# A two-layer graph network on one core: sorts of stage one spread over whole groups, one-hots of the source sum 256 wide

### What does this kernel compute?

```python
def _L0_gnn_ref(features, row, col, edge_weight):        # stage one
    gathered = features[col] * edge_weight[:, None]
    return jax.ops.segment_sum(gathered, row, num_segments=12500)

def _L1_gnn_ref(x, edge_src, edge_dst, edge_sh, edge_scalars, fc_w1, fc_w2):   # stage two
    h = jax.nn.relu(edge_scalars @ (fc_w1 / np.sqrt(8))) * np.sqrt(2.0)
    w = (h @ (fc_w2 / np.sqrt(256))).reshape(E, 4, 8, 8)
    ...                                                   # per-edge products of x[edge_src], edge_sh and w
    return jax.ops.segment_sum(edge_features, edge_dst, num_segments=12500) * (1.0 / np.sqrt(E / N))

x = _layernorm(x + _L0_gnn_ref(x, src, dst, edge_weight))         # row=src, col=dst
x = _layernorm(x + _L1_gnn_ref(x, src, dst, edge_attr_4, edge_attr_8, fc_w1, fc_w2))
```

### What was edited?

The group sizes become 32, 44, 60, 64, 64, 64, and `WIN0` becomes 256. Groups 0 and 1 are now added in two halves of the partitions a block (`unit` 2). The steps of each sort are laid by an estimated cost over the whole group before it. Tasks of the group's sort and of the hybrid sort alternate one by one within a step. In the first group ScalarE makes the one-hots of the even blocks and VectorE those of the odd ones. The steps of the hybrid sort and of the hybrid blocks are chosen from an estimated load of VectorE; most hybrid blocks fall into the last group.

```diff
-SIZES = (32, 48, 62, 62, 62, 62)
+SIZES = (32, 44, 60, 64, 64, 64)
-WIN0 = 320
+WIN0 = 256
 def unit(g):
-    return 2 if cols_of(g) == P else 4
+    return 2 if g < 2 else 4
+def cost(name):
+    return 0.5 if is_exchange(name) else 0.9 if is_fold(name) else 0.3
 def sort_steps(g):
-    steps = SIZES[g - 1] if g else SIZES[0]
-    for limit in range(3, 9):
-        step, j, load = {}, 0, 0
-        for n in sort_names(g):
-            if is_fold(n) or load == limit:
-                j, load = j + 1, 0
-            step[n] = j
-            load += is_exchange(n)
-        if j < steps - LEAD and (g > 1 or limit == 8):
-            return step
+    if g == 0:
+        return prologue_steps()
+    names, steps = sort_names(g), SIZES[g - 1] - LEAD
+    total = sum(map(cost, names))
+    step, j, done = {}, -1, 0.0
+    for n in names:
+        level = int(done * steps / total)
+        j = max(level, j + 1) if is_fold(n) else max(level, j)
+        step[n] = j
+        done += cost(n)
+    return step
-HBEGIN = 84
...
-HREADY = max(HSTEP.values()) + 3
-SPREAD = NA - SIZES[-1]
-HTAKES = list(range(HREADY, SPREAD, 4))
-HTAKES += [SPREAD + (NA - 4 - SPREAD) * n // (HB - len(HTAKES)) for n in range(HB - len(HTAKES))]
+def vector_load(i):
+    g = group_of(i)
+    load = 0.8 + 0.67 * (made(i + 1) - made(i)) + (0 if by_scalar(i) else 1.1) + 0.2
+    if g + 1 < GROUPS:
+        load += sum(cost(n) for n, j in SORT_STEP[g + 1].items() if j == i - BEGIN[g])
+    return load
+def by_scalar(i):
+    return i < SIZES[0] and i % 2 == 0
+HSTART = SIZES[0] + 8
+HCOST, HSORT = 4.0, 1.15
+def hybrid_steps(level):
+    step, i, free, last = {}, HSTART, 0.0, None
+    for n in HNAMES:
+        c = HSORT if is_exchange(n) else 2 * cost(n)
+        while free <= 0 or (is_fold(n) and last == i):
+            i += 1
+            free = min(free, 1.0) + level - vector_load(i)
+        step[n] = i
+        last = i
+        free -= c
+    takes, free = [], 0.0
+    for i in range(last + 3, NA - 3):
+        free = min(free + level - vector_load(i), HCOST)
+        if free >= HCOST / 2 and len(takes) < HB:
+            takes.append(i)
+            free -= HCOST
+    return step, takes
+LEVEL = next(v for v in (4.0 + 0.05 * n for n in range(60)) if len(hybrid_steps(v)[1]) == HB)
+HSTEP, HTAKES = hybrid_steps(LEVEL)
...
             for i in range(NA):            # ScalarE
-                if i + 1 < SIZES[0]:
+                if i + 1 < NA and by_scalar(i + 1):
                     one_hots(i + 1)
...
+            def sorts(i):                  # VectorE
+                g = group_of(i) + 1
+                mine = [n for n in sort_names(g) if SORT_STEP[g][n] == i - BEGIN[g - 1]] if g < GROUPS else []
+                hers = [n for n in HNAMES if HSTEP[n] == i]
+                for task, other in itertools.zip_longest(mine, hers):
+                    if task:
+                        sort(g, task)
+                    if other:
+                        hsort(other)
...
-                if SIZES[0] <= i + 1 < NA:
+                if i + 1 < NA and not by_scalar(i + 1):
                     one_hots(i + 1)
...
-                if g + 1 < GROUPS:
-                    sort(g + 1, i - BEGIN[g])
-                hsort(i)
+                sorts(i)
```

More of the change, by code:

```diff
@@ L1 @@
+import itertools
 from contextlib import ExitStack
@@ L77, in width, with apart @@
     return SIZES[g] * T // halves_of(g)
+def apart(g):
+    return unit(g) // halves_of(g)
 def group_of(s):
@@ L111, in is_exchange, with prologue_steps @@
     return name[0] in ("row", "across", "halves")
-def sort_steps(g):
-    steps = SIZES[g - 1] if g else SIZES[0]
-    for limit in range(3, 9):
-        step, j, load = {}, 0, 0
-        for n in sort_names(g):
-            if is_fold(n) or load == limit:
-                j, load = j + 1, 0
-            step[n] = j
-            load += is_exchange(n)
-        if j < steps - LEAD and (g > 1 or limit == 8):
-            return step
+def cost(name):
+    return 0.5 if is_exchange(name) else 0.9 if is_fold(name) else 0.3
+def prologue_steps():
+    step, j, load = {}, 0, 0
+    for n in sort_names(0):
+        if is_fold(n) or load == 8:
+            j, load = j + 1, 0
+        step[n] = j
+        load += is_exchange(n)
+    return step
+def sort_steps(g):
+    if g == 0:
[6 more added lines that the diff above has]
+        j = max(level, j + 1) if is_fold(n) else max(level, j)
+        step[n] = j
+        done += cost(n)
+    return step
 SORT_STEP = [sort_steps(g) for g in range(GROUPS)]
@@ L153, with made @@
 HCOPY = {n: i for i, n in enumerate(filter(is_exchange, HNAMES))}
[L154 to L161, removed]
-HREADY = max(HSTEP.values()) + 3
-SPREAD = NA - SIZES[-1]
-HTAKES = list(range(HREADY, SPREAD, 4))
-HTAKES += [SPREAD + (NA - 4 - SPREAD) * n // (HB - len(HTAKES)) for n in range(HB - len(HTAKES))]
+def made(i):
+    if i == NA:
+        return NA + 1
+    g = group_of(i)
+    if g + 1 == GROUPS:
+        return NA + 1
+    done = -(-SIZES[g + 1] * (i - BEGIN[g]) // (SIZES[g] - LEAD))
+    return BEGIN[g + 1] + 1 + min(SIZES[g + 1], done)
+def vector_load(i):
+    g = group_of(i)
+    load = 0.8 + 0.67 * (made(i + 1) - made(i)) + (0 if by_scalar(i) else 1.1) + 0.2
[25 more added lines that the diff above has]
+HSTEP, HTAKES = hybrid_steps(LEVEL)
 def order_a(i):
@@ L285, in gnn_kernel @@
         oh0 = [v.rearrange("p (t n) -> p t n", t=T) for v in oh0]
+        sq0 = same[:, :, :, :].rearrange("p q t n -> p (q t n)")[:, T * WIN0:2 * T * WIN0].rearrange("p (t n) -> p t n", t=T)
         keys2 = [early(COLS) for _ in range(2)]
@@ L294, in gnn_kernel @@
         low = early(1)
-        base_i = [early(64).bitcast(I32) for _ in range(2)]
+        base_i = [early(P).bitcast(I32) for _ in range(2)]
         sent = comb[:, 0:SLOTS, :, :]
-        sq0 = x1[:, 0:T * WIN0].rearrange("p (t n) -> p t n", t=T)
         hone = x1[:, 0:HWIN * SB // 2].bitcast(BF16).rearrange("p (w n) -> p w n", w=HWIN)
@@ L372, in gnn_kernel, with made_by_scalar @@
         block = ctx.enter_context(nc.Block())
[L374 to L384, removed]
+        lone = made(min(i for n, i in HSTEP.items() if is_fold(n)) - 1) - 2
+        def made_by_scalar(i):
+            return sum(by_scalar(m) for m in range(i))
         def bank(a):
@@ L749, in one_hots @@
             def one_hots(s):
+                g, u, n = group_of(s), s - BEGIN[group_of(s)], order_a(s)
                 if s == 0:
-                    eng.wait_ge(s_rel, 1)
                     eng.wait_ge(s_iota0, 1)
+                eng.wait_ge(s_rel, g + 1)
                 if s > 0:
-                    eng.wait_ge(s_oh0a, s)
+                    eng.wait_ge(s_oh0a, made_by_scalar(s))
                 for t in range(T):
-                    at = column(0, s, t)
+                    at = column(g, u, t)
                     last = nc.scalar.activation(sq0[:, t, :], iota0, ACT.Square, scale=-1.0,
-                                                bias=rel0[0][:, at:at + 1])
+                                                bias=rel0[g % 2][:, at:at + 1])
                 last.then_inc(s_sq0, 1)
[L761 to L764, removed]
+                eng.wait_ge(s_sq0, made_by_scalar(s) + 1)
+                if n >= 4:
+                    eng.wait_ge(s_acc0, n - 3)
+                nc.scalar.activation(oh0[n % 4], sq0, ACT.Relu, scale=-1.0, bias=onescol[:, :])\
                     .then_inc(s_oh0a, 1)
@@ L957, in fold @@
                             last.then_inc(s_fold, 1)
-                units = width(g) // 2
+                units = width(g) // apart(g)
                 if step["lowest"] == j:
                     eng.wait_ge(s_sort, done("lowest"))
-                    nc.tensor.transpose(fold_ps[0][0:units, 0:P], src_f[:, 0:width(g):2], ident[:, :])\
+                    nc.tensor.transpose(fold_ps[0][0:units, 0:P], src_f[:, 0:width(g):apart(g)], ident[:, :])\
                         .then_inc(s_fold, 1)
@@ L968, in sum_rows @@
             def sum_rows(n, rows):
[L970 to L973, removed]
                 if n >= 2:
@@ L981, in scatter @@
             def scatter(s):
+                if by_scalar(s):
+                    eng.wait_ge(s_oh0a, made_by_scalar(s) + 1)
+                else:
+                    eng.wait_ge(s_oh0, order_a(s) - made_by_scalar(s) + 1)
                 eng.wait_ge(s_pull[s % SLOTS], 16 * T * (s // SLOTS + 1))
@@ L985, in hscatter @@
             def hscatter(h):
+                eng.wait_ge(s_oh0, order_h(h) - made_by_scalar(HTAKES[h] + 1) + 1)
                 eng.wait_ge(s_hmsg, h + 1)
@@ L1265, in one_hot, with sort @@
                                 spread(rel[:, (HB + a) * T:(HB + a + 1) * T], 2, WIN), ALU.is_equal).then_inc(s_one, 1)
-            def sort(g, j):
-                now = lambda name: SORT_STEP[g].get(name) == j
+            def sort(g, task):
+                now = lambda name: name == task
                 before = lambda name: SORT_POS[g][name]
@@ L1324, in sort @@
```

(19 more changed lines are left out.)

### Where does the old version spend its time?

One profiled execution on the slowest core, in us unless ns is written; L12 is line 12 of the kernel. 1 busy time (PEld: TensorE's weight loads), 2 busy tenths in 40 slices (PEclk: granted clock), 3 DMA queues, 4 the chain that ended last, 5 costly groups with the idle time before them and its releaser, 6 DMA issues. The chain is left out here.

```text
span 4065.4 us, 75633 instructions
## 1 busy us (share of the span) xinstructions
PE 3286.3 (81%) x18827; PEld 2366.1 (58%) x18827; DVE 3239.1 (80%) x7098; ACT 2397.0 (59%) x7492; POOL 2795.5 (69%) x2915
## 2 busy tenths in 40 slices
PE   7777965655888889777588888888888888888887
PEld 6554643433555556333566666666666666666666
DVE  6657878887987897777478888888888888888885
ACT  5774423333333333111178888888888888888883
POOL 0657776556777777777377777777777777777771
PEclk9999999999855555665599999999999999999996
DMA  2111221111212122111111111111111111111110
GB/s 70 36 37 40 47 40 30 30 29 29 39 37 41 36 40 40 28 24 23 60 29 28 28 28 28 28 28 28 28 30 28 28 28 28 28 28 28 28 28 21
DMA packets 230917, 132.62 MB, mean 33 GB/s; under 512 B 106208, under 2 KB 222120, under 8 KB 230584
## 3 DMA queue, kind: packets, MB, share of 16 engines
q0 software_dynamic: 92160, 47.37, 9.0%
q1 hardware_dynamic: 138552, 82.92, 7.2%
HBM read 95.69 MB, written 34.34 MB: 32 GB/s over the span
## 5 line engine op out<-in xcount | busy, mean ns | idle before, releaser
L638 POOL DMA_INDIRECT gat<-nodes,gidx x1568 | 1480.7, 944 | 486.3 <-issue 419.8
L625 POOL DMA_INDIRECT gat<-msgs,sh_sb x1312 | 1298.3, 990 | 651.5 <-issue 371.9
L1111 PE MATMUL ps_w<-w2s,hT 128*128 128x256 f32 x6272 | 1422.3, 380 | 0.4 <-DVE prod L1612 0.4
L1111 PEld LDWEIGHTS ps_w<-w2s,hT 128*128 128x128 f32 x6272 | 1193.2, 190 | 202.2 <-issue 1.3
L1618 DVE TENSOR_REDUCE red<-prod 128x192 f32<-128x1536 f32 x392 | 683.1, 1743 | 0.2
L942 PE MATMUL ps_w<-xwin,oht 128*128 128x32 f32 x2624 | 592.4, 389 | 17.1 <-ACT oht L732 7.9
L942 PEld LDWEIGHTS ps_w<-xwin,oht 128*128 128x128 f32 x2624 | 580.1, 324 | 22.6 <-issue 11.7
L836 ACT ACTIVATE hT<-ps_h 128x512 f32<-128x512 f32 x784 | 425.7, 594 | 252.5 <-PE ps_h L1100 228.7
L856 ACT ACTIVATE junk<-iota_sb,nrel 128x128 f32<-128x128 f32 x1568 | 496.6, 391 | 0.1
L732 ACT ACTIVATE oht<-ps_w 128x512 f32<-128x512 bf16 x328 | 196.6, 599 | 417.9 <-PE ps_w L933 415.3
L739 ACT ACTIVATE comb<-ps_w,wgt 128x32 f32<-128x32 f32 x1312 | 270.0, 289 | 283.4 <-PE ps_w L942 282.9
(11 more groups left out here) (183 smaller groups left out, 3874.6 us busy)
## 6 DMA issues: line engine op xcount, KB each, us to landing
hs<-es_split SPq DMA_DIRECT2D x294, 96.0 KB
gat<-nodes,gidx POOLq DMA_INDIRECT x1568, 2.4
msgs<-comb SPq DMA_DIRECT2D x328, 64.0 KB
gat<-msgs,sh_sb POOLq DMA_INDIRECT x1312
es_split<-es_b SPq DMA_DIRECT2D x147, 64.0 KB
es_sb<-es SPq DMA_DIRECT2D x49, 128.0 KB
xwin<-x SPq DMA_DIRECT2D x328, 16.0 KB
sh_sb<-sh SPq DMA_DIRECT2D x8, 392.0 KB, 5.9
```

The lines of the kernel that those rows point to most:

```text
L625: nc.gpsimd.indirect_dma_start(out=gat[:, q, t, :], out_offset=None, in_=msgs[g], in_offset=bass.IndirectOffsetOnAxis(ap=pull_i[g % 2][:, ...
L638: nc.gpsimd.indirect_dma_start(out=gat[:, q, t, :], out_offset=None, in_=table, in_offset=bass.IndirectOffsetOnAxis(ap=gidx[:, q, t:t + 1] ...
L1111: last = nc.tensor.matmul(ps_w[:, at, t % 2 * HID:(t % 2 + 1) * HID], hT[:, k % 2, c, t * P:(t + 1) * P], w2s[:, c, :], start=(c == 0), st ...
```

### How fast was the old version?

| | |
|---|---|
| median of 3 runs | 4070.34 us (4066.67 to 4071.46) |
| the profiled execution: its own time, its span | 4067.18 us, 4065.4 us |
| busy, share of the span: TensorE, VectorE, ScalarE, GpSimd | 81%, 80%, 59%, 69% |
| GpSimd pulls of stage one (L625) | 1312, from 107.6 to 1955.9 us |
| mean granted TensorE clock | 0.888 |

### Did it help?

Run time went down by 0.8%.

The kernel took 4037.53 us, the median of 4 runs (4034.74 to 4040.55), against 4070.9 us before (one run more than in the table above): a ratio of 0.992 with a 95% interval of 0.9903 to 0.9937. It is 33 us faster where 105 us were forecast, and the time lies above the range. The profiled execution took 4040.55 us, its span was 4038.8 us; between the two profiled executions the gain is 26.6 us.

A forecast was written before the change was run, and what follows sets the result against it. Stage one was held bound by GpSimd's pulls plus 173 us of slot waits. About 110 us from the dense middle, little from the first two groups, less a few us among hybrid blocks, made 105: 3965 us, between 3920 and 4015.

The forecast's parts named there:

- the dense middle would come to GpSimd's pace: Stage one, where both sorts run: spreading them thinner lets GpSimd pull at its own pace, worth about 110 us.
- the pace of the last group: Stage one, 1700 to 1800 us: 80 pulls in 100 us taken as GpSimd's own pace, 5.0 us a block.
- 173 us is the most that a better spread can bring: Stage one: GpSimd's waits for a free slot, 89.3 + 84.0 us, bound the gain; pulls and their issue stay.
- The first two groups gain little: Stage one, groups 0 and 1: little gain, with shared one-hots, two adds a block and few steps for the next sort.
- the second add: VectorE, groups 0 and 1: two adds a block set against the relief from narrower compares; no size given.
- Some 0.3 us a block: VectorE's narrower compares: each 395 ns compare falls by at most 79 ns, an estimate, some 0.3 us a block.
- The way to end slower: Last group: hybrid chains at clock 0.59 take 9 us a step, not 5; about 4150 us; slower given 0.06.

### Why was the prediction wrong?

The direction and the place were right: the gain lies wholly in GpSimd's pulls of stage one, and stage two took 2108.8 us for 2109.5. The size was not, 33 us for 105.

**The step that failed: the dense middle would come to GpSimd's pace, worth about 110 us.** The prediction took the pace of the last group, 5.0 us a block, for the stretch in which both sorts run. It looked at how busy VectorE was and not at what VectorE would wait for when its order changed. By the starts of the pulls, blocks 77 to 200 took 751.9 us before and 705.9 us after, 46 us less. From 600 to 1280 us GpSimd's waits for a slot fell from 119.6 to 64.0 us, not to nothing. The main cause is a wait that the change made longer: in each of the 113 hybrid exchanges (the compare-and-swap steps of the hybrid sort) VectorE needs ScalarE's copy of the weights, and ScalarE makes that copy last in its step, behind the chain of one-hot, pick and sending that starts with the same step. Waits for it rose from 40.0 to 131.6 us. With the copy put ahead of that chain alone, 85 of 113 times (7 of these no longer waiting for a step of the sort that they did not need), they fell to 29.1 us, GpSimd's slot waits from 600 to 1280 us fell to 0.6 us, and the kernel took 3990.2 us instead of 4037.5. So 47 of the missing 72 us are shown to be this wait. Of the 91.6 us by which the wait grew, 44.7 went with the alternation: with the old order within the steps put back alone the wait was 86.9 us and the kernel took 14 us less. The rest is put down to the spread of 113 exchanges over 86 steps instead of 58, which makes more of them the first of their step; no run shows that part alone.

**"173 us is the most that a better spread can bring" counted too much.** The 173 us are all of GpSimd's waits for a slot before. A pull that waits for a slot has its own issue, 371.9 / 1218 = 0.31 us, hidden in the wait. Of 173 us in 89 waits some 27 us come back as issue whenever the waits go. With the copy ahead of the chain the slot waits fell by 79.8 us (153.3 to 73.5) and the last pull came only 52.7 us earlier: issue grew by 18.5 us and the pulls themselves by 15.4 us. The pull's pace of 5.0 us a block, read from the last group, is not its pace beside the sorts: from 600 to 1280 us, with 0.6 us of slot waits left, 508 pulls started, 5.4 us a block.

**"The first two groups gain little."** Together they lost, in two parts that the word "little" hid. The first gained: its 32 blocks were pulled 18.3 us earlier (the last at 290.4 us for 308.7). VectorE now makes half of its one-hots, but no run takes that part alone. The second, group 1, lost 37.4 us: block 76 came 19.1 us later than before. Its slot waits, at 390 to 600 us, rose from 0.6 to 43.4 us. Adding group 1 in two halves a block, and not whole, is the larger part of it: at 320 columns, with the halves taken away alone, these waits fell from 44.2 to 6.0 us, block 76 came 39.9 us earlier and the kernel took 48 us less. Only group 1 changed in this, for the first, group 0, was added in halves before as well (64 adds of 64 partitions in its trace). I had named the second add and given it no number. Its busy 0.42 us in 44 steps makes 18.5 us; what makes the rest of the 39.9 was not taken apart.

**"Some 0.3 us a block" of relief from narrow compares.** As a bound it held. VectorE's work from first to last pull was 52.5 us less at 256 columns than at 320, 0.16 us for each of 328 blocks, and with the width alone put back to 320 the last pull came 40.9 us later: 30.1 us of it are waits for a slot, and the pulls themselves took 12.7 us more. The times differ by 50 us (4037.5 against 4087.5), but some 10 of these lie behind the last pull, where equal code differed by that much between executions. But a block of group 1 holds 512 of 44 x 512 sorted edges and covers on average 512 x 12,500 / 22,528 = 284 nodes, over 256, so the narrow form needs the halves. With one-hots 320 wide and group 1 added whole the kernel took 4039.4 us: the two together gave nothing that was measured, and the gain of the change is that of the rest, the spread, the sizes and the shared one-hots of the first group, less the new wait.

**The way to end slower**, a hybrid chain in the last group at the low clock, did not come: from 1700 to 1800 us GpSimd did 79 pulls at a granted clock of 0.64, and the last 64 blocks took 325.4 us for 323.8 before. The 9 us a step that it was priced with stood in no row.

What stays open: with the copy ahead of the chain and group 1 whole at 320 columns together, the kernel took 3990.2 us, no less than with the copy alone (and the last pull came 1.7 us earlier), though 26.7 us of slot waits were gone. 25 us of them went into longer pulls and their issue. How much of that the wider operations make, and how much VectorE's denser work, was not taken apart.

### What carries over to other kernels?

Before work is spread thinner, list what each small piece waits for on other engines and where that helper stands in the other engine's own order: a copy at the end of a step is free behind much work and a stall behind little. When waits on a slot are added up as a possible gain, take off the issue time hidden in each and look whether the freed engine runs as fast beside the busier neighbour. A narrower operation that forces a second pass in one group must be priced with that pass.

### What did the runs show of the hardware?

A pull is not of one length. In the kernel with the copy ahead, 320 columns and group 1 whole it took 938 ns at the least, 947 in the median and 2537 at the most. The timelines of GpSimd and VectorE show pulls of 1.75 and 1.83 us in that kernel, beside an unbroken row of VectorE operations that take two inputs from SBUF:

```profile
914.09 0.97 POOL L682 DMA_INDIRECT gat<-msgs,sh_sb  x1 [0.30 <-issue]
915.37 1.75 POOL L682 DMA_INDIRECT gat<-msgs,sh_sb  x1 [0.30 <-issue]
917.42 1.83 POOL L682 DMA_INDIRECT gat<-msgs,sh_sb  x1 [0.30 <-issue]
919.55 0.94 POOL L682 DMA_INDIRECT gat<-msgs,sh_sb  x1 [0.30 <-issue]
```

```profile
915.36 0.29 DVE L1485 TENSOR_TENSOR x<-x 128x128 f32<-128x128 f32 x1
915.56 0.29 DVE L1486 TENSOR_TENSOR x<-x 128x128 f32<-128x128 f32 x1
915.76 0.45 DVE L1489 COPY_PREDICATED x<-x 128x128 f32<-128x128 int32 x1
915.99 0.50 DVE L1490 COPY_PREDICATED x<-x 128x128 f32<-128x128 int32 x1
916.28 0.34 DVE L1347 TENSOR_TENSOR sh_sb<-sh_sb 128x128 f32<-128x128 f32 x1
```

Both sides stretch: the predicated copies take 0.45 and 0.50 us, where the median of the changed kernel is 0.30. Over 600 to 1280 us of the kernel shown, 74 pulls had two-input operations beside them for at least 0.90 of their first 0.94 us: 33 of these took over 1.2 us, with a mean of 1.3 us over the 74. Of 164 pulls with less than 0.2 us of such operations 2 did, with a mean of 0.98 us. With the copy ahead alone it was 17 of 88 of the former kind, but in the changed kernel only 4 of 76, so the overlap is not enough by itself; the cause is argued from what lay beside, no run took these operations away. The Trainium skill, "SBUF — State Buffer", section "Who interferes with whom", says that a VectorE instruction with two SBUF inputs contends with a GpSimd instruction that reads SBUF. A pull reads its row numbers from there (`gat<-msgs,sh_sb`), and the trace of the kernel shown agrees with it, 33 of 74 against 2 of 164; that of the changed kernel, with 4 of 76, does so only weakly.

TensorE's granted clock fell from 1.00 to a mean of 0.57, mostly the lower of its two levels, between the changed kernel's windows of 1300 to 1400 and 1400 to 1500 us, after a stretch with TensorE 92% busy; the pulls stayed at 78 in both, so it cost the pulls nothing there.
